# Recurrence layer of a four-layer network: running maximum kept as a distance from the next key, denominators of first visits summed on VectorE

## Time and profile before

| what | value |
|---|---|
| three runs | 2440.85, 2432.51, 2559.37 us (median 2440.85) |
| profiled execution, its own time | 2432.74 us |
| its span on the slowest core | 2431.0 us |
| busy over the whole span | PE 82%, DVE 74%, ACT 58%, POOL 27% |
| 40 us at 1440 to 1480 us (first pair) | PE 37.66, DVE 38.74, ACT 28.29 us busy, TensorE clock 1.00 |
| 40 us at 1600 to 1640 us (start of the second pair) | PE 31.66, DVE 38.66, ACT 32.40 us busy, clock 1.00 |
| 60 us at 1940 to 2000 us (second pair) | PE 48.82, DVE 59.37, ACT 44.42 us busy, clock 1.00 |

### The profile page before, as it was taken

One profiled execution on the slowest core, in us unless ns is written; L12 is line 12 of the kernel. 1 busy time (PEld: TensorE's weight loads), 2 busy tenths in 40 slices (PEclk: granted clock), 3 DMA queues, 4 the chain that ended last, 5 costly groups with the idle time before them and its releaser, 6 DMA issues. The chain is left out here.

```text
span 2431.0 us, 64950 instructions; the slowest of 8 cores (2410.3 to 2431.0 us)
## 1 busy us (share of the span) xinstructions
PE 1995.4 (82%) x26828; PEld 1396.3 (57%) x26828; DVE 1801.5 (74%) x3733; ACT 1412.9 (58%) x1977; POOL 651.0 (27%) x1558
## 2 busy tenths in 40 slices
PE   2899998999999999767675898978898978785767
PEld 2898998999999953656363332333322322274645
DVE  4777776777777466655765999999999998765565
ACT  3677777777777521255232777776767776435423
POOL 4777776777777423000000000000000000000000
PEclk9999999999999999788686999999999999987878
DMA  9898898889888617730513000112121306752142
GB/s 285 253 260 255 255 260 246 249 265 263 253 265 255 191 62 248 217 105 14 169 40 120 1 35 5 65 64 80 51 102 44 108 26 230 235 186 105 43 140 105
DMA packets 149125, 373.92 MB, mean 154 GB/s; under 512 B 14304, under 2 KB 27360, under 8 KB 144864
## 3 DMA queue, kind: packets, MB, share of 16 engines
q1 hardware_dynamic: 141920, 357.19, 47.6%
q10 hardware_dynamic: 6912, 12.59, 1.3%
HBM read 306.37 MB, written 63.36 MB: 152 GB/s over the span
## 5 line engine op out<-in xcount | busy, mean ns | idle before, releaser
L348 ACT ACTIVATE stat_y<-stat_conv_ps,stat_rstd 128x384 f32<-128x384 f32 x512 | 494.0, 970 | 213.1 <-PE stat_conv_ps L373 201.8
L373 PE MATMUL stat_conv_ps<-stat_patches,held 128*64 128x64 f32 x12288 | 497.4, 224 | 38.9 <-issue 35.6
L373 PEld LDWEIGHTS stat_conv_ps<-stat_patches,held 128*64 128x64 f32 x12288 | 475.2, 139 | 45.9 <-issue 42.3
L390 PE MATMUL stat_gram_ps<-stat_y 128*64 128x193 f32 x2048 | 419.5, 328 | 2.7 <-issue 2.4
L391 PE MATMUL stat_gram_ps<-stat_y 128*64 128x129 f32 x2048 | 370.7, 275 | 2.3 <-issue 2.1
L504 DVE BATCH_NORM_STATS2 stat_raw<-stat_patches 128x6 f32<-128x192 f32 x1024 | 290.1, 346 | 29.4 <-DMA stat_patches<-patches 28.9
L323 POOL TENSOR_TENSOR stat_rstd<-stat_var,stat_half 64x4 f32<-64x4 f32 x256 | 304.1, 1188 | 18.2
L530 DVE TENSOR_SCALAR stat_patches<-stat_patches,stat_group 128x384 f32<-128x384 f32 x768 | 304.9, 453 | 0.0
L392 PE MATMUL stat_gram_ps<-stat_y 128*64 128x65 f32 x2048 | 286.5, 221 | 1.9 <-issue 1.6
L392 PEld LDWEIGHTS stat_gram_ps<-stat_y 128*64 128x64 f32 x2048 | 252.8, 137 | 5.2 <-issue 4.9
L390 PEld LDWEIGHTS stat_gram_ps<-stat_y 128*64 128x64 f32 x2048 | 239.9, 138 | 2.7 <-issue 2.1
(11 more groups left out here) (351 smaller groups left out, 4129.5 us busy)
## 6 DMA issues: line engine op xcount, KB each, us to landing
stat_patches<-patches SPq DMA_DIRECT2D x512, 384.0 KB, 4.7
held<-after SPq DMA_DIRECT2D x20, 768.0 KB, 8.1
held<-after SPq DMA_DIRECT2D x5, 3072.0 KB, 13.6
f_again<-after SPq DMA_DIRECT2D x16, 768.0 KB, 5.8
after<-wkv_h ACTq DMA_DIRECT2D x48, 256.0 KB, 2.0
wkv_h_again<-after SPq DMA_DIRECT2D x14, 768.0 KB, 7.8
held<-L_toeplitz SPq DMA_DIRECT2D x1, 6144.0 KB, 24.3
held<-x SPq DMA_DIRECT2D x3, 2048.0 KB, 17.4
```

Source lines behind the costliest of these rows:

```text
L348: act.activation(to, of, ACT.Identity, scale=deviations(s, j)).then_inc(read_act, 1)
L373: ins = pe.matmul(conv_ps[64 * image:64 * image + 64, b % BANKS, PATCHES * c:PATCHES * (c + 1)], toeplitz[:, CHUNK * (s % CHUNKS) + GROUP ...
L390: pe.matmul(bank[0:64, 0:CH + 1], here[:, 0:B3], here, start=first, stop=final, skip_group_check=True)
```

```diff
     def fractions_made(i, u, which):
-        return i * folds(UNITS) + folds(u) + which + 1
+        return i * 2 * BLOCKS + 2 * seconds(u) + which + 1
+
+    def first_fractions_made(i, u, which):
+        return i * 2 * BLOCKS + 2 * firsts(u) + which + 1
...
-        k, v, gate = (kvg[:, n, :] for n in range(3))
+        kvg = sb("kvg", [P, TILES, TOKENS + 2])
+        steps, v, gate = kvg[:, 0, :], kvg[:, 1, 0:TOKENS], kvg[:, 2, 0:TOKENS]
         h = sb("h", [P, SLOTS, T])
 
-        top = sb("top", [P, 2, T + 2])
-        gap = sb("gap", [P, 2, T])
+        gap = sb("gap", [P, 2, T + 1])
...
+        minus_wk = sb("minus_wk", [P, 7, P])
+        col = sb("col", [P, 11, TILES])
+        LNG, LNB, WD, U, OB, DECAY, MINUS_DECAY, BONUS, PAST, MINUS_TWICE, ZERO = range(11)
...
+        def steps_at(b):
+            return b * T + (1 if b >= STEPS // 2 else 0)
+
+        def steps_read(u):
+            t, s, d, c = unit(u)
+            return steps[:, steps_at(c) + d:steps_at(c) + d + T]
+
+        def backward_visit(t, b):
+            return (t * STEPS + STEPS - 1 - b) * 2 + 1
+
+        def forward_visit(t, b):
+            return (t * STEPS + b) * 2
+
+        def flip(d, a):
+            return a if d == 0 else a[:, ::-1]
...
-                if which == 0:
-                    act.wait_ge(trend, i * 3 * UNITS + max(3 * e + 3, 0))
+                if which == 1:
+                    act.wait_ge(sums, i * 4 * UNITS + max(4 * e + 2, 0))
+                    act.activation(v[:, b * T:(b + 1) * T], job_ps[:, m % BANKS, :], ACT.Copy).then_inc(job_read, 1)
+                    return
+
+                if b:
+                    e = max(e, backward_visit(t - 1, b - 1))
+                act.wait_ge(trend, i * UNITS + max(e + 1, 0))
+                sign, first = (-1.0 if d else 1.0), (1 if b == 0 else 0)
+                if b == STEPS // 2:
+                    act.activation(steps[:, steps_at(b) - 1:steps_at(b)], job_ps[:, m % BANKS, 0:1], ACT.Identity,
+                                   scale=sign, bias=col[:, MINUS_DECAY, t:t + 1])
+                act.activation(steps[:, steps_at(b) + first:steps_at(b) + T], job_ps[:, m % BANKS, first:T], ACT.Identity,
+                               scale=sign, bias=col[:, MINUS_DECAY, t:t + 1]).then_inc(job_read, 1)
+
+            def turn_round(i, u):
+
+                t, s, d, c = unit(u)
+                if d == 0:
+                    before = backward_visit(t, c - 1 if c > STEPS // 2 else c)
                 else:
-                    act.wait_ge(sums, i * 4 * UNITS + max(4 * e + 2, 0))
-                act.activation((k, v)[which][:, b * T:(b + 1) * T], job_ps[:, m % BANKS, :], ACT.Copy).then_inc(job_read, 1)
+                    before = forward_visit(t, c)
+                act.wait_ge(trend, i * UNITS + before + 1)
+                here = steps[:, steps_at(c) + (1 if c == 0 else 0):steps_at(c) + T]
+                act.activation(here, here, ACT.Identity, scale=-1.0, bias=col[:, MINUS_TWICE, t:t + 1]).then_inc(recast, 1)
 
             def exps(i, u):
-                t, d, body = unit(u)[0], unit(u)[2], BODY[unit(u)[2]]
-                here, mine = gap[:, u % 2, :], own[:, u % 3, 0, body]
+                d, body = unit(u)[2], BODY[unit(u)[2]]
+                ahead, here = gap[:, d, body], gap[:, d, SHIFTED[d]]
+                mine, theirs = own[:, u % 3, 0, body], own[:, u % 3, 1, body]
                 n = i * 4 * UNITS + 4 * u
-                if u >= 3:
-                    act.wait_ge(frac_made, fractions_made(i, u - 3, second(u - 3)))
-
-                act.wait_ge(trend, i * 3 * UNITS + 3 * u + 3)
-                act.activation(mine, here, ACT.Relu, bias=col[:, MINUS_DECAY, t:t + 1]).then_inc(weighted, 1)
-                act.activation(here, here, ACT.Relu, bias=col[:, DECAY, t:t + 1], scale=-1.0).then_inc(weighted, 1)
+                if u >= 3 and second(u - 3):
+                    act.wait_ge(frac_made, fractions_made(i, u - 3, 1))
+
+                act.wait_ge(trend, i * UNITS + u + 1)
+                act.activation(mine, ahead, ACT.Relu).then_inc(weighted, 1)
+                act.activation(theirs, ahead, ACT.Relu, scale=-1.0).then_inc(weighted, 1)
                 act.wait_ge(weighted, n + 1)
                 act.activation(mine, mine, ACT.Exp, scale=-1.0).then_inc(weighted, 1)
                 act.wait_ge(weighted, n + 2)
-                act.activation(here, here, ACT.Exp, scale=-1.0).then_inc(weighted, 1)
+                act.activation(here, theirs, ACT.Exp, scale=-1.0).then_inc(weighted, 1)
 
             def invert(i, u):
                 below = ratio[:, u % 2, 0, :]
-                act.wait_ge(frac_made, fractions_made(i, u, 0))
                 if u >= 2:
                     act.wait_ge(folded, i * folds(UNITS) + folds(u - 2) + 1)
-                act.activation(below, frac_ps[:, 0, :], ACT.Ln).then_inc(inverse, 1)
+                if second(u):
+                    act.wait_ge(frac_made, fractions_made(i, u, 0))
+                    act.activation(below, frac_ps[:, 0, :], ACT.Ln).then_inc(inverse, 1)
+                else:
+                    act.wait_ge(fraction, first_fractions_made(i, u, 0))
+                    act.activation(below, below, ACT.Ln).then_inc(inverse, 1)
                 act.wait_ge(inverse, i * 2 * UNITS + 2 * u + 1)
                 act.activation(below, below, ACT.Exp, scale=-1.0).then_inc(inverse, 1)
 
@@ -1695,8 +1739,11 @@
                         exps(i, v + 1)
                         if not second(v + 1):
                             copy(i, v + 1, 1)
-                        if v + 2 < UNITS and not second(v + 2):
-                            copy(i, v + 2, 0)
+                        if v + 2 < UNITS:
+                            if second(v + 2):
+                                turn_round(i, v + 2)
+                            else:
...
+            def differences(i, m, t, b):
+
+                pe.wait_ge(job_read, i * TILES * JOBS + max(m - BANKS + 1, 0))
+                bank, first = job_ps[:, m % BANKS, :], (1 if b == 0 else 0)
+                to, last = bank[:, first:T], t != MIDDLE
+                here = lambda s: xn[:, s, b * T:(b + 1) * T]
+                before = lambda s: xn[:, s, b * T + first - 1:(b + 1) * T - 1]
+                pe.matmul(bank, minus_wk[:, BLOCK[t, t], :], here(t), start=True, stop=False, skip_group_check=True)
+                if t != MIDDLE:
+                    pe.matmul(bank, minus_wk[:, BLOCK[MIDDLE, t], :], here(MIDDLE), start=False, stop=False, skip_group_check=True)
+                    pe.matmul(to, wk[:, BLOCK[MIDDLE, t], :], before(MIDDLE), start=False, stop=False, skip_group_check=True)
+                ins = pe.matmul(to, wk[:, BLOCK[t, t], :], before(t), start=False, stop=last, skip_group_check=True)
+                if t == MIDDLE:
+                    for s, half in ((0, slice(0, 64)), (2, slice(64, 128))):
+                        pe.matmul(bank[half], minus_wk[:, BLOCK[s, t], half], here(s), start=False, stop=False, skip_group_check=True)
+                    for s, half in ((0, slice(0, 64)), (2, slice(64, 128))):
+                        ins = pe.matmul(to[half], wk[:, BLOCK[s, t], half], before(s), start=False, stop=True, skip_group_check=True)
+                ins.then_inc(job_made, 1)
+
             def keys_and_values(i, u):
                 t, s, d, b = unit(u)
                 if u <= 1:
...
-                product(i, kv_job(t, b, 0), wk, t, b)
+                differences(i, kv_job(t, b, 0), t, b)
                 product(i, kv_job(t, b, 1), wv, t, b)
 
             def ends(i, b):
...
                 image, last = second_ahead_of(i, u) if not first else (0, 0)
-                if i == 0 and u == 0:
-                    pe.wait_ge(diagonals, 1)
-                for which in range(2 if second(u) else 1):
+                if first:
+                    pe.wait_ge(diagonals, 2)
+                for which in range(2):
                     pe.wait_ge(sums, i * 4 * UNITS + 4 * u + 3 + which)
                     if which == 0:
-                        if i or u:
-                            pe.wait_ge(inverse, i * 2 * UNITS + 2 * u - 1)
+                        pe.wait_ge(inverse, i * 2 * UNITS + 2 * u - 1)
                     elif first:
...
-                    fractions(i, v)
+                    if second(v):
+                        fractions(i, v)
...
             dve.tensor_tensor(col[:, BONUS, :], col[:, DECAY, :], col[:, U, :], ALU.subtract).then_inc(prepared, 1)
-
-            def flip(d, a):
-                return a if d == 0 else a[:, ::-1]
-
-            def top_carry(i, u):
-                t, s, d, c = unit(u)
-                at, end = EDGE[d], EDGE[1 - d]
-                if s == 0:
-                    dve.memset(top[:, d, at:at + 1], NEG_INF).then_inc(trend, 1)
-                else:
-                    dve.tensor_copy(top[:, d, at:at + 1], top[:, d, end:end + 1]).then_inc(trend, 1)
 
             def top_scan(i, u):
```

(99 more changed lines are left out.)

## The result

Over 20 runs each, the changed kernel takes 2450.65 us in the median and the kernel before 2435.73 us. Some executions of either kernel are lengthened at a lower clock on one or both halves of the chip, and the ratios in this document leave those out. The ratio is 1.0045, with a 95% interval of 1.0027 to 1.0063: about 11 us slower, where 26 us less was forecast. The profiled execution took 2436.73 us (span 2434.9 us).

The account below looks back on a forecast made before the run. VectorE was taken to set the pace: 64 us saved less 32 added, less 6 of new waits and 2 for weights and first products, against 1 or 2 of old waits, gains about 26: 2438 to 2412 us, 8 in 10 within 2397 to 2436.

Parts of the forecast that it names:

- The sum for VectorE: Recurrence layer: subtraction and carry gone from 96 units save 64 us, 48 longer first visits add 32 us; 32 us net.
- On TensorE it comes out even: Per new block two more products for differences, two fewer for the same first visit's denominator; even, still below VectorE.
- the negated weights: 2 us taken for these and the longer first product of each pair.
- beside VectorE as long as it keeps its lead: ScalarE's added pass per second visit, 48 times about 0.7 us, 34 us, lies beside VectorE while ScalarE keeps its lead.
- 6 us of new waits in all: First pair, around units that load tables and make gates: VectorE's next scan waits for turned steps, 6 us.
- The rival: ScalarE's pass delays next scan and division in every second visit by about 0.8 us; near 2447 us, no own chance given.

## Why the prediction was wrong

**Outcome and main cause.** The change was forecast to save 26 us (2412 from 2438 us), and made the kernel 0.45% slower (interval 0.27 to 0.63%), some 11 us. The saving on VectorE is real, but new waits of VectorE ate it: in the recurrence layer they grew from 10.1 to 55.1 us (median of the cores). The largest measured cause is the doubled key product on TensorE for the first two blocks of each tile, at the starts of the pairs above all. With one half of that product left out for these blocks, 12 of 48, the changed kernel was 11 us faster and level with the kernel before (ratio 1.0000, 0.9977 to 1.0023).

**The sum for VectorE: right.** The prediction took 0.60 us for the subtraction and 0.07 us for the carry off each of 96 units and added 0.67 us to each of 48 first visits, 32 us net. After the change the added instruction takes 0.67 us to the next start. A first visit in the second pair takes 8.39 us against 8.44 us before (1836.54 to 1844.98), and a second visit in which nothing waits 8.25 us against 8.96 us. With three edits that reduce the waits (the last paragraph of this section), the kernel ran at 0.9922 of the time before, 19 us less, with the same VectorE instructions.

**"On TensorE it comes out even": the step that failed.** Two products came and two went, per block and first visit, and TensorE's busy time in the layer hardly moved (706.70 to 702.92 us between 1280 and 2110 us, slowest cores). But they are not in the same units. TensorE computes keys two units ahead, and the products that left stood behind the scans of first visits.

- At the start of a pair the doubled product stands straight before VectorE's first scans. The prediction allowed 2 us for this and the negated weights; the waits there grew from 5.8 to 12.9 us, and were 5.5 us with the short product.
- At the seam between two tiles, two of the eight doubled key products of a tile fall into the last two second visits of the tile before, where both bonus products remain. The step of TensorE from unit to unit grew there by 1.71 us (7.57 to 9.28 us with no gap) and is longer than the 8.25 us that VectorE needs for such a visit. The waits around these seams grew from 1.4 to 12.2 us. With the short product 8.8 us of them stayed, so most of this growth has another cause: VectorE, with shorter visits, reaches TensorE's results sooner. That is argued, and no run shows it alone.
- In the last two first visits, the denominator products left and no keys took their place: TensorE stood idle for 9.49 us.

An even balance over the tile hid all three.

**ScalarE "beside VectorE as long as it keeps its lead": right in kind, mis-sized.** The prediction allowed 6 us of new waits in all. The wait for turned steps alone was 23.1 us. It comes where ScalarE has fallen behind, as behind the table loads for the gates: the pass stands behind four weight passes, and VectorE's scan, which before needed nothing from ScalarE in a second visit and overlapped its delay, now waits for all of them. Around the table loads in the middle of the first pair the kernel before lost 1.07 us and the changed one 2.87, 2.58 and 0.72 us. Moving the passes one unit earlier brought this wait to zero and shortened the layer by 7.0 us; leaving them out, by 7.5 us. So it is their place that costs and not their work, as far as one execution of each can tell. About 15 of the 23.1 us were not a loss of their own: without the passes VectorE waited 7.7 us more for bonus products and 7.7 us more for weights. The Trainium skill ("ScalarE: Activation LUTs", "What ACT_TABLE_LOAD costs") gives about 1283 ns for a table load; the trace agrees, with 1.28 us.

**The rival: a time on the right side, by a reason that did not hold.** The strongest way to the other side was put near 2447 us (its own 38 us against 32 saved make 2444), by ScalarE holding up every second visit by 0.8 us. The kernel did become slower, but the waits for turned steps fell on 14 of the 48 second visits, and with the turning passes left out altogether the ratio was still 1.0018. ScalarE alone does not carry the outcome.

**A cause that was not in the prediction: the clock of TensorE.** After the 9.49 us of idleness its next product took 2.07 us at a granted clock of 0.50, against 1.02 to 1.12 us at 1.00 elsewhere: the lower of its two levels (1.2 and 2.4 GHz) and the higher. That the engine runs at the lower level when idle is also what the Trainium skill says ("TensorE: Matmul & The Clock Gate", "Part 1: The HAM clock gate"). Between 1480 and 1520 us the granted clock was 0.87 on the slowest core, where the kernel before had 0.96. Over the whole layer it hardly differed, 0.93 to 0.96 against 0.95 to 0.96 before. Two products on constants in each of the last two first visits of a tile took the waits just behind the idle stretches from 3.7 to 0.7 us, and the waits at the next seam grew by as much. Alone they gave no gain in the time of the kernel that can be told (ratio 1.0056), so this is a small part at most.

**What adds up and what stays open.** With the products on constants, the turning one unit earlier and the short first keys together, the layer was 33 us shorter, and with each of them alone 5, 7 and 15 us, 27 us in sum. The kernel with all three is at 0.9922, where the forecast was 2412 of 2438 us, 0.989. VectorE's waits there are still 26.5 us against 10.1 us before, half of them for bonus products. Why these remain was not separated, and no run shortened key products anywhere but in the first two blocks of a tile.

## What to carry to other kernels

When engines run ahead of each other, an exchange of work has to be balanced for each unit in each engine's own program order: place every added and removed instruction in the unit in which that engine issues it, and look at the start of the loop, where the first result is waited for at once, and at its seams, where the units ahead and the units behind meet. An added pass on an engine that is not the bottleneck can cost by what it is queued behind and by who needs it next; if it can be issued one unit earlier, try that. A wait that is removed may come back behind the next result: of the 23.1 us of waits for turned steps only 7 to 8 us of the layer were won. Work taken off a helper engine may leave a hole in which it idles; here its next product ran at half the clock. Look at all cores before you size a wait: the slowest one here waited 23.2 us where the others waited 14.2 to 14.8 us.

## What the runs showed of the hardware

- The idle gap on TensorE: 9.49 us without work, then a pair of matmul instructions of 128x512 in 2.07 us at a granted clock of 0.50, instead of 1.02 us at 1.00.
- The busy time of an instruction on VectorE is longer than what it costs in a dense stream: a 128x512 subtraction is busy 0.69 us and the next starts after 0.60 us. The trace's busy times of the removed and added instructions differ by more than the 32 us by starts: 96 times 0.685 and 84 times 0.14 us less, 48 times 0.75 us more, which is about 42 us.
- The scan took the same time whichever way its two operations stood: 1.28 us with add and max, and 1.28 us with max and add, over 128x512. With a constant as its initial value it took 1.22 us.
- A Relu over 128x512 on ScalarE took 614 to 628 ns without a bias column and 707 to 720 ns with one.
